# The last stage of a graph network in plain float32 products instead of rounded halves and rests

### What is the reference?

```python
# last stage, per graph; x is the result of the three layers plus the input
h = jnp.maximum(_layernorm(x, axis=-1), 0.0)
Wh = jnp.einsum('bnf,fo->bno', h, W)                 # projection, 256x256 by 256x256
e = (Wh @ a1)[:, :, None] + (Wh @ a2)[:, None, :]    # node scores
e = jnp.where(e > 0, e, 0.2 * e)
e = jnp.where(adj > 0, e, NEG_INF)
attention = jax.nn.softmax(e, axis=2)
kth = jax.lax.top_k(attention, 16)[0][:, :, -1:]
attention = jnp.where(attention < kth, 0.0, attention)
x = x + jax.nn.elu(jnp.einsum('bij,bjo->bio', attention, Wh))
```

### What was edited?

In the last stage the transposed normalised input, the output weight and the attention columns stay float32; their rests are no longer made. The projection and the node score rows become plain float32 products. The four tiles keep their memory, the rows after them (`node_rows`) keep their two parts, and waits on the rests become waits on the copies.

```diff
@@ -74,7 +74,7 @@
 
 
         state = sb("state", [P, GROUPS, TILES, D], F32)
-        w1_hi = sb("w1_hi", [P, KB, HIDDEN], F32R)
+        w1_hi, w1_f32 = sb_two("w1_hi", "w1_f32", [P, KB, HIDDEN])
         w1_lo = sb("w1_lo", [P, KB, HIDDEN], F32R)
         w2_hi = sb("w2_hi", [P, FB, D], F32R)
         w2_lo = sb("w2_lo", [P, FB, D], F32R)
@@ -82,13 +82,13 @@
         vec = sb("vec", [P, LAYERS, NV, D], F32)
         mask = sb("mask", [P, 2, TILES, N], BF16)
         prob = sb("prob", [P, TILES, N], F32)
-        x_hi = sb("x_hi", [P, TILES, D], F32R)
+        x_hi, x_f32 = sb_two("x_hi", "x_f32", [P, TILES, D])
         x_lo = sb("x_lo", [P, TILES, D], F32R)
         pt_hi, final_pt = sb_two("pt_hi", "final_pt", [P, GRAPHS, NB, N])
         pt_lo = sb("pt_lo", [P, GRAPHS, NB, N], F32R)
         h = sb("h", [P, TILES, D], F32)
         h_bias = sb("h_bias", [P, 2, TILES, D], F32)
-        ht_hi = sb("ht_hi", [P, KB, TOK], F32R)
+        ht_hi, ht_f32 = sb_two("ht_hi", "ht_f32", [P, KB, TOK])
         ht_lo = sb("ht_lo", [P, KB, TOK], F32R)
         g_raw = sb("g_raw", [P, 2, TOK], F32)
         gt_hi, gt_f32 = sb_two("gt_hi", "gt_f32", [P, FB, TOK])
@@ -137,20 +137,19 @@
               for i in range(2)]
         row_ps = t_ps[:, 0, :]
         node_rows = w1_hi[:, 0, TOK:2 * TOK]
-        fht_hi = [ht_hi, w1_hi[:, :, 0:TOK]]
-        fht_lo = [ht_lo, w1_lo[:, :, 0:TOK]]
+        fht = [ht_f32, w1_f32[:, :, 0:TOK]]
         elu_exp_part = vec[:, 1, 0:TILES, :]
         below_zero = vec[:, 2, 0:TILES, :]
         pt_ps = z_ps[:, 0:2, :]
         agg_ps = z_ps[:, 0:2, :].rearrange("p b (c d) -> p (b c) d", d=D)
-        wo_hi, wo_lo = x_hi[:, 0:KB, :], x_lo[:, 0:KB, :]
+        wo = x_f32[:, 0:KB, :]
         wo_raw = vec[:, 0, 2:2 + KB, :]
         weight = w_raw[:, 0, :].rearrange("p (c n) -> p c n", n=N)
         last_scaled, last_neg = prob[:, :, :], h_bias[:, 0, :, :]
         fprob = [prob[:, :, :], vec[:, 0, 0:TILES, :]]
 
         wa = src_dst[:, 0, :]
-        wa_hi, wa_lo = (part[:, KB, :].rearrange("p (k m) -> p k m", k=KB) for part in (x_hi, x_lo))
+        wa_wide = x_f32[:, KB, :].rearrange("p (k m) -> p k m", k=KB)
 
 
         const_loaded = sem("const_loaded")
@@ -225,11 +224,9 @@
         xin_loaded = sem("xin_loaded")
         adj2_loaded = [sem(f"adj2_loaded{i}") for i in range(2)]
         wo_loaded = sem("wo_loaded")
-        wo_hi_done = sem("wo_hi_done")
-        wo_split = sem("wo_split")
+        wo_copied = sem("wo_copied")
         wa_done = sem("wa_done")
-        wa_hi_done = sem("wa_hi_done")
-        wa_split = sem("wa_split")
+        wa_spread = sem("wa_spread")
         x1_done = sem("x1_done")
         mask3_done = sem("mask3_done")
         wh_done = sem("wh_done")
@@ -892,7 +889,7 @@
                 elif d == 0:
                     act.wait_ge(pt_done, UNITS)
                 else:
-                    act.wait_ge(wo_split, 1)
+                    act.wait_ge(wo_copied, 1)
                     act.wait_ge(wa_done, 1)
                 nc.scalar.activation(fprob[p], s_ps[:, :, :], ACT.Relu,
                                      scale=1.0 - SLOPE).then_inc(edges_done, 1)
@@ -915,7 +912,7 @@
                 if not first:
                     negative_rest(k - 1)
                 if two_more:
-                    h_hi(k + 2, UNITS, fht_hi[p])
+                    h_hi(k + 2, UNITS, fht[p])
                 if not more:
                     transposed_hi(UNITS + k, pt_ps, final_pt)
                 if not first:
@@ -954,15 +951,15 @@
 
             act.wait_ge(wo_loaded, 2 * DMA)
             act.wait_ge(agg_done, UNITS)
-            nc.scalar.activation(wo_hi, wo_raw, ACT.Copy).then_inc(wo_hi_done, 1)
+            nc.scalar.activation(wo, wo_raw, ACT.Copy).then_inc(wo_copied, 1)
             final_norm(0)
             for f in range(FB):
                 gelu(last, UNITS - 1, f)
-            h_hi(0, UNITS)
+            h_hi(0, UNITS, fht[0])
             final_norm(1)
             fetch_table(ACT.Exp)
             rows_hi(0)
-            h_hi(1, UNITS, fht_hi[1])
+            h_hi(1, UNITS, fht[1])
             final_edges(0, 0)
             final_norm(2)
             act.wait_ge(x1_done, GROUPS - 1)
@@ -1130,32 +1127,31 @@
 
 
             def project(d, p):
-                t_hi, t_lo = fht_hi[p], fht_lo[p]
-                pe.wait_ge(ht_split, KB * (UNITS + d + 1))
+                pe.wait_ge(ht_hi_done, KB * (UNITS + d + 1))
                 first = isinstance(d, int) and d == 0
                 if first:
-                    pe.wait_ge(wo_split, 1)
+                    pe.wait_ge(wo_copied, 1)
                 else:
                     pe.wait_ge(wh_copied, 2 * d)
                 for c in range(TILES):
                     if first and c % 2 == 0:
                         pe.wait_ge(res2_done, 2 * UNITS - 1 + c // 2)
                     at = slice(c * P, (c + 1) * P)
-                    ins = split_product(y_ps[:, c, :],
-                                        [(t_hi[:, k, at], t_lo[:, k, at],
-                                          wo_hi[:, k, :], wo_lo[:, k, :]) for k in range(KB)])
+                    for k in range(KB):
+                        ins = nc.tensor.matmul(y_ps[:, c, :], fht[p][:, k, at], wo[:, k, :],
+                                               start=(k == 0), stop=(k == KB - 1))
                     if c % 2:
                         ins.then_inc(wh_done, 1)
 
             def node_score_rows(d, p):
 
-                pe.wait_ge(ht_split, KB * (UNITS + d + 1))
+                pe.wait_ge(ht_hi_done, KB * (UNITS + d + 1))
                 if isinstance(d, int) and d == 0:
-                    pe.wait_ge(wa_split, 1)
-                split_product(row_ps,
-                              [(wa_hi[:, k, :], wa_lo[:, k, :],
-                                fht_hi[p][:, k, :], fht_lo[p][:, k, :]) for k in range(KB)]
-                              ).then_inc(rows_done, 1)
+                    pe.wait_ge(wa_spread, 1)
+                for k in range(KB):
+                    ins = nc.tensor.matmul(row_ps, wa_wide[:, k, :], fht[p][:, k, :],
+                                           start=(k == 0), stop=(k == KB - 1))
+                ins.then_inc(rows_done, 1)
 
             def final_scores(d, p):
 
@@ -1401,11 +1397,11 @@
                     wait_alone(dve, res1_done, u + 1)
                 return block_stats(lambda c: h[:, c, :], c0, c1)
 
-            def h_low(v, hi=ht_hi, lo=ht_lo):
+            def h_low(v):
                 for k in range(KB):
                     dve.wait_ge(ht_hi_done, KB * v + k + 1)
-                    nc.vector.tensor_tensor(lo[:, k, :], t_ps[:, k, :],
-                                            hi[:, k, :].bitcast(F32), ALU.subtract
+                    nc.vector.tensor_tensor(ht_lo[:, k, :], t_ps[:, k, :],
+                                            ht_hi[:, k, :].bitcast(F32), ALU.subtract
                                             ).then_inc(ht_split, 1)
 
             def feed_low(t, f):
@@ -1466,14 +1462,8 @@
                 nc.vector.tensor_tensor(pick[:, :], ident[:, 0:P // 2:P // 4],
                                         ident[:, P // 2:P:P // 4], ALU.add).then_inc(pick_set, 1)
                 for q in range(KB):
-                    ins = nc.vector.tensor_copy(four_ways(wa_hi[:, q, :]), column_pair(q))
-                ins.then_inc(wa_hi_done, 1)
-                dve.wait_ge(wa_hi_done, 1)
-                for q in range(KB):
-                    ins = nc.vector.tensor_tensor(four_ways(wa_lo[:, q, :]), column_pair(q),
-                                                  four_ways(wa_hi[:, q, :]).bitcast(F32),
-                                                  ALU.subtract)
-                ins.then_inc(wa_split, 1)
+                    ins = nc.vector.tensor_copy(four_ways(wa_wide[:, q, :]), column_pair(q))
+                ins.then_inc(wa_spread, 1)
 
             def four_ways(row):
                 return row.rearrange("p (r s w) -> p r s w", r=2, s=2)
@@ -1678,14 +1668,9 @@
             norm2(UNITS - 2)
             for f in range(3, FB):
                 feed_low(UNITS - 1, f)
-            h_low(UNITS)
             residual2(UNITS - 1, 0)
             rows_low(0)
-            dve.wait_ge(wo_hi_done, 1)
-            nc.vector.tensor_tensor(wo_lo, wo_raw, wo_hi.bitcast(F32), ALU.subtract
-                                    ).then_inc(wo_split, 1)
             final_moments(GROUPS - 3)
-            h_low(UNITS + 1, fht_hi[1], fht_lo[1])
             final_moments(GROUPS - 2)
             final_logits(0, 0)
             residual2(UNITS - 1, 1)
@@ -1709,8 +1694,6 @@
                 if more:
                     final_logits(k + 1, 1 - p)
                 final_invert(k)
-                if two_more:
-                    h_low(UNITS + k + 2, fht_hi[p], fht_lo[p])
                 if more:
                     select(k + 1, 1 - p, follows=two_more)
                 if first:
```

### Where does the old version spend its time?

How to read it: one execution, slowest core, us unless ns; L and a number is a source line. 1 busy time by engine, 2 the same in 40 slices (tenths; PEclk the granted TensorE clock), 3 DMA queues, 4 the chain that set the end, 5 groups by cost and what they waited for, 6 DMA issues and landing times. The chain is left out here.

```text
span 1578.8 us, 34466 instructions
## 1 busy us (share of the span) xinstructions
PE 1539.1 (97%) x10250; PEld 1409.4 (89%) x10266; DVE 1358.7 (86%) x4028; ACT 1219.9 (77%) x2414; POOL 874.2 (55%) x724
## 2 busy tenths in 40 slices
PE   7999999999999999999999999999999999988997
PEld 5999999999998999999999988999999999977886
DVE  7799999999889787887878788888888887799997
ACT  5787888888877777777777787777777777678997
POOL 2364655556454554545555454666666666757673
PEclk8899999999999999999999999999999999999999
DMA  7201111020101000000000101100101010212322
GB/s 273 94 34 64 36 34 66 33 66 7 48 8 34 14 7 13 7 10 10 7 13 7 40 28 48 39 21 20 40 20 40 20 40 14 67 54 80 96 77 67
DMA packets 55057, 66.94 MB, mean 42 GB/s; under 512 B 2656, under 2 KB 47200, under 8 KB 54880
## 3 DMA queue, kind: packets, MB, share of 16 engines
q1 hardware_dynamic: 55008, 66.35, 13.1%
HBM read 53.76 MB, written 12.58 MB: 42 GB/s over the span
## 5 line engine op out<-in xcount | busy, mean ns | idle before, releaser
L982 PE MATMUL y_ps<-w_hi,gt_hi 128*128 128x256 f32 x1536 | 439.1, 286 | 6.2 <-DVE w_lo L1443 6.2
L983 PE MATMUL y_ps<-w_lo,gt_hi 128*128 128x256 f32 x1536 | 434.9, 283 | 0.0
L984 PE MATMUL y_ps<-w_hi,gt_lo 128*128 128x256 f32 x1536 | 434.9, 283 | 0.0
L764 ACT ACTIVATE z_ps<-z_ps,b_col 128x512 f32<-128x512 f32 x384 | 254.3, 662 | 148.7 <-PE z_ps L984 133.4
L1413 DVE TENSOR_TENSOR gt_lo<-z_ps,gt_hi 128x512 fp32r<-128x512 f32 x384 | 262.3, 683 | 54.5 <-ACT gt_hi L767 52.8
L982 PE MATMUL z_ps<-ht_hi,w_hi 128*128 128x512 f32 x768 | 305.2, 397 | 0.4 <-DVE ht_lo L1407 0.3
L982 PEld LDWEIGHTS y_ps<-w_hi,gt_hi 128*128 128x128 f32 x1536 | 294.9, 192 | 8.7 <-DVE w_lo L1443 6.8
L983 PE MATMUL z_ps<-ht_lo,w_hi 128*128 128x512 f32 x768 | 300.9, 392 | 0.0
L984 PE MATMUL z_ps<-ht_hi,w_lo 128*128 128x512 f32 x768 | 299.8, 390 | 0.0
L546 POOL TENSOR_TENSOR h_bias<-h,vec 128x1024 f32 (+1 forms) x48 | 116.2, 2421 | 330.5 <-DVE neg_max L1370 278.0
L983 PEld LDWEIGHTS y_ps<-w_lo,gt_hi 128*128 128x128 f32 x1536 | 295.0, 192 | 1.9
(11 more groups left out here) (155 smaller groups left out, 3404.4 us busy)
## 6 DMA issues: line engine op xcount, KB each, us to landing
h_bias<-in_adj SPq DMA_DIRECT2D x18, 512.0 KB, 4.1
state<-in_x SPq DMA_DIRECT2D x16, 512.0 KB, 3.6
mask<-mask_store SPq DMA_DIRECT2D x32, 256.0 KB, 2.7
w_raw<-in_x SPq DMA_DIRECT2D x16, 512.0 KB, 3.5
out_x<-state SPq DMA_DIRECT2D x15, 512.0 KB, 3.2
w_raw<-in_adj SPq DMA_DIRECT2D x13, 512.0 KB, 4.7
w_raw<-in_w SPq DMA_DIRECT2D x10, 512.0 KB, 4.4
mask_store<-mask SPq DMA_DIRECT2D x16, 256.0 KB, 4.7
```

What stands on the lines that cost most here:

```text
L764: nc.scalar.activation(z_ps[:, f % RING, :], z_ps[:, f % RING, :], ACT.Gelu, bias=b1_col[:, bass.ds(l * FB + f, 1)]).then_inc(g_done, 1)
L982: nc.tensor.matmul(out_ap, l_hi, r_hi, start=(first and n == 0), stop=False)
L983: nc.tensor.matmul(out_ap, l_hi, r_lo, start=False, stop=False)
L984: ins = nc.tensor.matmul(out_ap, l_lo, r_hi, start=False, stop=(last and n == len(pairs) - 1))
```

### How fast was the old version?

| what | value |
|---|---|
| median of 3 runs | 1578.06 us (1575.54 to 1580.77) |
| profiled execution, its own time | 1580.63 us |
| span of its profile | 1578.8 us |
| TensorE (PE) busy | 1539.1 us, 97% |
| VectorE (DVE) busy | 1358.7 us, 86% |
| ScalarE (ACT) busy | 1219.9 us, 77% |
| GpSimd (POOL) busy | 874.2 us, 55% |
| granted TensorE clock, mean | 0.99 |

### What was predicted before the run?

The prediction took VectorE to bound the last stage's early steps and TensorE the late ones: 1578.06 + 8 (late) - 7.5 (early) - 1 (entry) = 1577.6 us, given as 1577.5 us, between 1571 and 1585 us.

### Faster or slower?

The kernel needs nearly the same time, 0.3% less.

Over 20 runs each, the changed kernel took 1574.82 us (median, 1570.94 to 1580.81) and the kernel before 1579.37 us (1575.54 to 1585.99). The ratio is 0.997, with a 95% interval of 0.9957 to 0.9982: a real gain of about 4.6 us, or 0.3%.

A forecast was written before the change was run, and what follows sets the result against it.

The forecast's parts named there:

- Late steps, plus 8 us: Last stage, eighth edge pass to last: TensorE-bound steps grow from 11.15 to about 12.1 us, +8 us over eight steps.
- TensorE has no gap to absorb it: Late steps of the last stage: TensorE, busy 24.89 of 25 us, must lengthen each step by the added 1.0 us.
- Early steps, minus 7.5 us: Last stage, second to eighth edge pass: VectorE falls from 13.5 to 12.25 us, still the bound; six steps give 7.5 us.
- Entry, minus 1 us: Entry to the last stage: two rests and the weight's rest leave VectorE, much of it under the last contraction: -1 us.
- The end, forecast as unchanged: Last stage after the last edge pass: the prediction's sum has no term for this stretch.
- The strongest rival, 1586 us: Early steps, held by hidden dependences, give nothing back; late ones pay 8 us: 1586 us; chance 0.25 for slower by over 0.3%.

### Why was the prediction right, and which of its steps missed?

The forecast was 1577.5 us, within 1571 to 1585; measured were 1574.82 us against 1579.37 before. The time lies in the range, and the frame held: steps of the last stage bound by VectorE give back, steps bound by TensorE pay. But the forecast started from 1578.06 us and so saw a change of only -0.5 us, where the medians moved by -4.6 and the profiled stage by -5.0. That the centre was off by 2.7 us and not by 4.1 is luck of the starting value, 1.3 us too low. Two terms of the sum missed (late steps, and the end of the stage), a third was too large (entry), and the fourth, the early steps, came out in size for a reason that was in part another.

Steps are counted below from one edge pass to the next, ScalarE's pass over a group's attention scores, one a step. "Early" are the six steps from the second to the eighth edge pass, "late" the eight from there to the sixteenth. "The negation" is VectorE's change of sign of the row maxima, 128x4 numbers, before the exponentials.

**Main cause, shown.** The change takes the rests, 1.25 us a step, and with them most of a wait behind GpSimd off VectorE, which bound the early steps, and adds plain float32 passes on TensorE, which cost in the late steps. The early steps fell from 80.79 to 72.68 us, the late ones grew from 89.17 to 94.37. With VectorE's half alone (rests not made, products still from three rounded parts) the kernel took 1567.36 us against 1582.82; with TensorE's half alone (plain products, rests made for nothing) 1583.92. In the profiles of the last stage the halves are -12.3 and +4.2 us, both together -5.3. That is less than their sum of -8.1, in the main for two reasons: with both, TensorE's longer step bounds the early steps too (1.8 us), and either half alone takes away a small wait of TensorE in the late steps, which can be won only once (1.3 us).

**Late steps, plus 8 us: mechanism right, size too large.** The forecast was 11.15 to about 12.1 us a step, which is +7.6 over eight steps and was counted as +8; it came to 11.85, and eight steps cost 5.2 us. The plain projection takes 3.45 us against 2.88, and the node rows 1.72 against 1.38: +0.91 us, close to the +0.95 forecast. But TensorE was not the only bound there before: its node rows began 0.05 us after VectorE's rest was done, and it waited some 0.15 us a step for it. With the rests alone removed, a late step fell from 11.15 to 10.95 us; most of them from 11.12 to 10.94, and 10.94 + 0.91 is the 11.85 measured. "TensorE has no gap to absorb it" was the step that failed; a busy time of 24.89 of 25 us hides so small a wait.

**Early steps, minus 7.5 us: right in size, partly by luck.** Measured: -8.1 us. The forecast took 1.25 us off VectorE's 13.5 us and expected 12.25, VectorE still the bound. In fact four of the six steps landed on TensorE's 11.85 us. VectorE's 13.5 us of busy time held waits: its negation took 1.47 to 2.25 us in five of the six steps, ending with GpSimd's addition, and 0.17 us alone. With the rests gone VectorE comes to it at another moment, and the six negations together fell from 10.0 to 2.7 us. VectorE was freed of 7.5 + 7.3 us over six steps. No more than 9.7 could be used, because TensorE needs 11.85 us a step; 8.1 were, because two steps, in which VectorE has 1.8 and 2.1 us of the last layer's normalisation besides, still took 12.16 and 13.08 us. So two errors, the waits that were not seen and TensorE's bound, nearly cancelled. Moving the negation to ScalarE before the change, with all rests still made, brought the kernel to 1571.06 us from 1582.82 and the profiled stage to 196.8 us, below the 200.1 that the change reaches.

**Entry, minus 1 us: too large.** From the first to the second edge pass 0.66 us were won. But from the last copy of the last layer to the first edge pass 0.34 us were lost (12.72 against 12.38 us), as much as one plain node row product costs more than the rounded one. Together that is -0.3 us.

**The end, forecast as unchanged, gave 1.75 us.** From the 16th edge pass on, 24.33 us became 22.58. Before, the next-to-last negation met GpSimd (1.49 us, at 1549.36); after it took 0.45 us. Moving the negation to ScalarE alone brings this stretch to 22.45 us, and with the rests made and the wait still there (1.93 us) it stays at 24.03. This term was missing from the sum.

**The strongest rival, 1586 us, fell.** It had the early steps held by dependences that VectorE's busy time hides, and giving nothing back; they gave back 8.1 us. It was right that the busy time hid something, but that was a wait behind GpSimd, which mostly went with the rests. With the plain products alone, and VectorE's work kept, the early steps do stay (80.58 us against 80.79) and the late ones pay 5.5 us.

**Plain float32 against rounded parts.** Three rounded passes over 256 columns take 0.36 us, and one plain product 3.45/8 = 0.43 us. By the Trainium skill (FP8 and Floating Point Precision, "TensorE Precision Notes") a true float32 product is four passes through the array. By that rule it would be 4/3 of three passes, 0.48 us as an estimate from 0.36; the trace has 0.43, and the measurement decides. So a plain product is the dearer one on TensorE, and pays only where the engine that makes the rests is the bound.

### What carries over to other kernels?

Busy time in a profile can be waiting: compare the duration of the smallest operations of an engine from step to step, and where one swings (0.17 against 2.25 us), look for the engine whose instruction ends at the same moment. Before you trade work between engines in a pipeline, write down each engine's own need per step without such waits; a step lands on the greatest of them, and relief beyond the second greatest buys nothing. In the late steps before the change TensorE, ScalarE and VectorE were busy 24.89, 24.64 and 24.53 of 25 us, so there was next to nothing to win by relieving one. Nor is an engine's idle time free to use: after the change ScalarE was busy 23.18 of 25 us, and still the 0.20 us of the negation moved onto it lengthened each step by 0.24 us, because TensorE waits for the rows that ScalarE makes next.

### What did the runs show of the hardware beyond what was expected?

- A VectorE operation on 128x4 numbers was held for up to 2.25 us by a GpSimd addition in SBUF, and recorded as busy.
- Whether it was held depended on where in GpSimd's pair of additions it fell. In the kernel before five of the six early negations started 0.13 to 0.94 us behind the start of an addition and took 1.47 to 2.25 us; the late ones, but for one, started some 2.3 us behind the start of the first, about 0.1 us before its end or just after it, and took 0.17 us. The pipeline kept one phase or the other for many steps, so two step lengths stood in one loop (13.15 and 11.12 us). That VectorE's extra moments in the 14.2 us step before the eighth edge pass moved the phase is only inferred from where the length changes.
- GpSimd's mask instruction (2.78 us, 128x1024) held the same negation only in its last part: negations begun up to 1.68 us behind its start took 0.17 us, those begun 1.78 us or more behind it took 0.42 to 1.00 us and ended with it. The three longer early negations of the kernel after (0.69 to 0.77 us) are of this kind.
- With the negation on ScalarE, a group of four VectorE operations with two inputs in SBUF took 2.35 us where 0.88 us of it lay under the addition, against 1.67 elsewhere. The Trainium skill (SBUF — State Buffer, "Who interferes with whom") says that such operations contend with a GpSimd instruction that reads SBUF; the trace agrees.
